# A fused decoder layer: wide value products, an earlier selection product, and a new order of the last expert tiles

## What was changed

Six edits. The value products take up to three neighbouring pairs of `Vbd` as moving operand (102 columns for 34; the 68 extra are written over by the following products, or not read). The selection products `s_x` by `onehot` wait for the first two query copies, no longer for all four. The constant columns of `Vbd` are written by GpSimd, and no longer by VectorE in `block_values`. The state sum of step 30 goes through GpSimd's sum of halves. After the loop, expert products, gate products and turns stand in another order, and `x2_turn` waits per tile. Tile 7's mixed output and projection get PSUM banks of their own, the residual is put into the projection's bank by an identity product, and its gelu is split in two halves; VectorE then takes moments and norm straight from PSUM.

```diff
             def mix_values(un):
...
                 for j in range(PAIRS):
-                    mm = pe.matmul(psA[:, 2, 34 * j:34 * (j + 1)], PT[:, j, :],
-                                   Vbd[:, (un // 2) * PAIRS + j, :, :], start=True, stop=True)
+                    g = (un // 2) * PAIRS + j
+                    w = min(3, B * PAIRS - g)
+                    mm = pe.matmul(psA[:, 2, 34 * j:34 * (j + w)], PT[:, j, :], Vbd[:, g:g + w, :, :], start=True, stop=True)
...
-            pe.wait_ge(qt_ok, 4)
+            pe.wait_ge(qt_ok, 2)
             for k in range(HC):
...
+            pe.wait_ge(qt_ok, 4)
             for b in range(B):
...
             def x2_turn(b):
-                pe.wait_ge(x2_ok, 2 * b + 2)
                 dst = x2_bank(b)
                 for q in range(2):
+                    pe.wait_ge(x2_ok, 2 * b + q + 1)
...
+        def mix_bank(t):
+            return X[:, 0:H] if t < 7 else psS[:, 1, 0:H]
+        def proj_bank(t):
+            return X[:, H:2 * H] if t < 7 else psS[:, 3, 0:H]
...
-                if on_dve(t) == E // 2 and t >= 1:
+                if t == 6:
                     pe.wait_ge(y3_ok, t)
+                if t == 7:
+                    pe.wait_ge(lg_ok, 4)
...
-            sum_direct(STEPS - 2)
+            sum_paired(STEPS - 2)
             sum_direct(STEPS - 1)
+            gated_sum(5, 2)
+            y_turns(3)
             expert_pair(5, 3)
-            y_turns(3)
-            gated_sum(5, 2)
             gated_sum(5, 3)
...
-            for q in range(4):
+            for q in range(3):
                 expert_pair(7, q)
             mixed_turn(6)
+            expert_pair(7, 3)
             mixed_proj(6)
+            pe.wait_ge(ge_ok, 28)
+            pe.wait_ge(x2b_ok, 4)
+            pe.matmul(proj_bank(7), ident, x2b[:, 7, :], start=True, stop=False)
             mixed_turn(7)
             mixed_proj(7)
...
-            for q in range(4):
+            for q in range(3):
                 gelu(7, q)
             copy_mixed(6)
+            act.wait_ge(ex_mm, E // 2 * NT)
+            act.wait_ge(pmix_mm, pe_mixes(5, 3))
+            for h in range(2):
+                act.activation(ge[31 % GE][:, h * H:(h + 1) * H], expert_bank(31)[:, h * H:(h + 1) * H], ACT.Gelu_apprx_tanh
+                               ).then_inc(ge_ok, 1)
             copy_mixed(7)
...
-                dve.tensor_copy(Vbd[:, :, :, HD:HD + 1],
-                                c[0:SC, C_VD:C_VD + 2].unsqueeze(1).unsqueeze(3).to_broadcast([SC, B * PAIRS, 2, 1])
-                                ).then_inc(vbd_ok, 1)
...
-            residual3(7)
-            norm3(7)
+            dve.wait_ge(ow_mm, 8)
+            moments(proj_bank(7), mv3[:, 7, :], mv3_ok)
+            norm3(7, proj_bank(7))
...
+            pool.wait_ge(L["pkC"], 16)
+            pool.tensor_copy(Vbd[:, :, :, HD:HD + 1],
+                             c[0:SC, C_VD:C_VD + 2].unsqueeze(1).unsqueeze(3).to_broadcast([SC, B * PAIRS, 2, 1])
+                             ).then_inc(weights_ok, 1)
...
-                if 1 <= s < STEPS - 1:
+                if s >= 1:
                     add_pair(s - 1)
```

More of the change, by code:

```diff
@@ L213, in decoder_layer @@
             sem(n) for n in ("mv2_ok", "mv3_ok", "ewh_ok", "ewl_ok", "ebh_ok", "ebl_ok", "top_ok"))
-        nm_ok, nm2_ok, nm3_ok, count_ok, late_ok = (sem(n) for n in ("nm_ok", "nm2_ok", "nm3_ok", "count_ok", "late_ok"))
+        nm_ok, nm2_ok, nm3_ok, count_ok, late_ok, weights_ok = (
+            sem(n) for n in ("nm_ok", "nm2_ok", "nm3_ok", "count_ok", "late_ok", "weights_ok"))
         stats_ok, stats2_ok = sem("stats_ok"), sem("stats2_ok")
@@ L590, in mixed_turn @@
                     if on_dve(t) == E // 2:
-                        mm = pe.transpose(X[:, m * P:(m + 1) * P], src, ident)
+                        mm = pe.transpose(mix_bank(t)[:, m * P:(m + 1) * P], src, ident)
                     else:
@@ L600, in mixed_proj @@
                 for m in range(HC):
-                    mm = pe.matmul(X[:, H:2 * H], cT[:, m, :], s_ow[:, m, :], start=m == 0, stop=m == HC - 1)
+                    mm = pe.matmul(proj_bank(t), cT[:, m, :], s_ow[:, m, :], start=m == 0 and t < 7, stop=m == HC - 1)
                 mm.then_inc(ow_mm, 1)
@@ L611, in _ @@
                     pe.wait_ge(bdk_ok, 2)
-                    pe.wait_ge(vbd_ok, 1)
+                    pe.wait_ge(vbd_ok, 2)
+                    pe.wait_ge(weights_ok, 1)
                     pe.wait_ge(ho_ok, 1)
@@ L860, in copy_mixed @@
                     act.wait_ge(wo_mm, NT)
-                act.copy(cT[:, :, :].rearrange("p m t -> p (m t)"), X[:, 0:H]).then_inc(cT_ok, 1)
+                act.copy(cT[:, :, :].rearrange("p m t -> p (m t)"), mix_bank(t)).then_inc(cT_ok, 1)
             for r in range(ITER):
@@ L1023, in block_values @@
                                       c[0:SC, C_VM:C_VM + 2].unsqueeze(1).unsqueeze(3).to_broadcast([SC, 2 * PAIRS, 2, HD]),
-                                      ALU.mult)
-                dve.tensor_copy(Vbd[:, :, :, HD:HD + 1],
-                                c[0:SC, C_VD:C_VD + 2].unsqueeze(1).unsqueeze(3).to_broadcast([SC, B * PAIRS, 2, 1])
-                                ).then_inc(vbd_ok, 1)
+                                      ALU.mult).then_inc(vbd_ok, 1)
             def scan(i):
@@ L1165, in mix @@
                     x_ = 2 * q + h
+                    if i == 31 and h == 1:
+                        dve.wait_ge(ge_ok, i + 2)
                     g, src = gates[:, t, x_:x_ + 1], ge[i % GE][:, h * H:(h + 1) * H]
@@ L1181, in residual3, with norm3 @@
                 moments(y3[:, t % 2, :], mv3[:, t, :], mv3_ok)
-            def norm3(t):
+            def norm3(t, src=None):
                 dve.wait_ge(rs3_ok, t + 1)
-                dve.tensor_scalar(fin[:, t, :], y3[:, t % 2, :], mv3[:, t, 0:1], rs3[:, t:t + 1], ALU.subtract,
+                dve.tensor_scalar(fin[:, t, :], y3[:, t % 2, :] if src is None else src, mv3[:, t, 0:1], rs3[:, t:t + 1], ALU.subtract,
                                   ALU.mult).then_inc(late_ok, 1)
```

## What the kernel has to compute

```python
x = layernorm(x + attn(x))          # B, S, H = 4, 256, 256; 16 heads; keys kept by importance, at most 52 slots
#   probs = softmax(q @ k.T / 4);  out = (probs @ v) @ Wo + bo
x = layernorm(x + ssm(ctx, x))      # 16 states, DI = 256: state = state * exp(d*A) + d*u*B;  y = sum_n state * C
#   y = (y + D*u) * silu(z), z = the attention output, normalised
x = layernorm(x + moe(x))
#   logits = x @ router_w + router_b; gates = the top 2 of the softmax, divided by their sum
#   out = (sum_e gates_e * gelu(x @ expert_w[e] + expert_b[e])) @ out_w + out_b
```

## The kernel as it stood

| | before |
|---|---|
| time, median of 3 runs | 266.66 us (266.64 to 267.76) |
| the profiled execution's own time | 265.24 us |
| its span in the profile | 263.4 us |
| busy: TensorE, VectorE, ScalarE, GpSimd | 225.9, 220.7, 157.6, 163.9 us |
| TensorE busy / VectorE busy, 60 to 160 us | 89.3 / 90.4 of 100 us |
| TensorE busy / VectorE busy, 188 to 228 us | 37.7 / 34.9 of 40 us |
| TensorE busy / VectorE busy, 239 to 254 us | 15.0 / 10.6 of 15 us |
| granted TensorE clock, 108 to 124 and 144 to 160 us | 0.83 and 0.89 |
| granted TensorE clock, 160 to 254 us | 1.00 |
| value products (line 419), all 128 | 16.9 us, 290 ns of one |
| GpSimd product sums (line 1324), all 30 | 39.2 us, 1306 ns of one |
| selection products (line 469), from 38.79 us | 4.30 us, after 2.07 us idle that the copies of `QT` ended |

### Its profile

One profiled execution on the slowest core, in us unless ns is written; L12 is line 12 of the kernel. 1 busy time (PEld: TensorE's weight loads), 2 busy tenths in 40 slices (PEclk: granted clock), 3 DMA queues, 4 the chain that ended last, 5 costly groups with the idle time before them and its releaser, 6 DMA issues.

```text
span 263.4 us, 3455 instructions
## 1 busy us (share of the span) xinstructions
PE 225.9 (86%) x1064; PEld 168.8 (64%) x1064; DVE 220.7 (84%) x404; ACT 157.6 (60%) x291; POOL 163.9 (62%) x152
## 2 busy tenths in 40 slices
PE   0897869997879999998998999978897999989972
PEld 0341339654466686876776897867685988877851
DVE  0399999999897898999968999999998599755863
ACT  2545698594593664767543666676677587524530
POOL 3337007979896977976993699684999178112002
PEclk9999886899799789788689799999999999999997
DMA  7990466374337363261525062304041500000001
GB/s 255 385 401 8 112 161 112 83 146 122 109 99 131 64 129 84 78 136 40 144 59 105 0 159 53 109 0 130 32 122 40 122 21 12 8 20 2 21 0 40
DMA packets 21244, 25.37 MB, mean 96 GB/s; under 512 B 1677, under 2 KB 19478, under 8 KB 20968
## 3 DMA queue, kind: packets, MB, share of 16 engines
q1 hardware_dynamic: 20328, 23.98, 34.2%
q10 hardware_dynamic: 898, 1.18, 1.3%
HBM read 23.96 MB, written 1.20 MB: 95 GB/s over the span
## 4 chain that ended last, share of the span: by engine, by line
PE 30%; DVE 17%; issue 5%; ACT 3%; POOL 2%; POOLq 0%; DVEq 0%; ACTq 0%
DVE psS L1033 5%; PE psA L555 3%; PE psA L556 3%; PE psA L562 3%; PE psS L382 3%; DVE prods L1042 3%; PE psS L601 2%; PE psS L575 2%; PE psA L419 2%; PE psA L553 2%; DVE s_wk L1170 2%; PE psS L528 1%; PE psS L374 1%; DVE s_wk L1168 1%; ACT L853 1%
## 5 line engine op out<-in xcount | busy, mean ns | idle before, releaser
L1314 POOL TENSOR_TENSOR dBu<-Bb,du 128x1024 f32<-128x1024 f32 x32 | 75.7, 2365 | 23.7 <-DVE psS L1033 22.6
L1033 DVE TENSOR_TENSOR_SCAN psS<-psS,dBu 128x512 f32<-128x512 f32 x64 | 78.0, 1220 | 2.2 <-ACT psS L709 2.1
L709 ACT ACTIVATE psS<-delta,aneg 128x256 f32<-128x256 f32 x128 | 55.1, 470 | 18.0 <-DVE prods L1042 16.9
L1042 DVE TENSOR_TENSOR prods<-psS,Cb 128x512 f32<-128x512 f32 x64 | 43.0, 673 | 0.0
L1324 POOL TENSOR_TENSOR psm<-prods 128x512 f32<-128x512 f32 x30 | 39.2, 1306 | 1.9 <-PE psS L382 1.9
L382 PE MATMUL psS<-psm,s_pkC 128*128 128x256 f32 x120 | 36.2, 432 | 0.8 <-POOL psm L1324 0.8
L382 PEld LDWEIGHTS psS<-psm,s_pkC 128*128 128x128 f32 x120 | 25.0, 220 | 6.0 <-issue 1.6
L1291 POOL TENSOR_SCALAR ve<-mv 128x1 f32<-128x1 f32 (+1 forms) x20 | 4.2, 210 | 39.3 <-DVE mv L1064 25.6
L555 PE MATMUL psA<-ew_hi,x2h 128*128 128x512 f32 x60 | 23.8, 397 | 0.0
L556 PE MATMUL psA<-ew_lo,x2h 128*128 128x512 f32 x60 | 23.6, 393 | 0.0
L562 PE MATMUL psA<-ew_hi,x2l 128*128 128x512 f32 x58 | 18.2, 395 | 0.0
(11 more groups left out here) (199 smaller groups left out, 475.0 us busy)
## 6 DMA issues: line engine op xcount, KB each, us to landing
Bb<-bc_rows SPq DMA_DIRECT2D x16, 512.0 KB, 7.0
Cb<-bc_rows SPq DMA_DIRECT2D x16, 512.0 KB, 5.4
prods<-in_ew SPq DMA_DIRECT2D x2, 512.0 KB, 8.2
s_xT<-in_xT SPq DMA_DIRECT2D x1, 1024.0 KB, 10.5
dBu<-in_ew SPq DMA_DIRECT2D x2, 512.0 KB, 11.3
s_x<-in_x SPq DMA_DIRECT2D x1, 1024.0 KB, 13.4
out<-th SPq DMA_DIRECT2D x8, 128.0 KB, 1.7
s_pkC<-in_pkC ACTq DMA_DIRECT2D x1, 577.5 KB, 4.3
```

The lines of the kernel that those rows point to most:

```text
L709: ins = act.activation(ring(i)[:, h * S:(h + 1) * S], delta[:, e, b * S:(b + 1) * S], ACT.Exp, scale=aneg[:, n:n + 1])
L1033: dve.tensor_tensor_scan(ring(i), ring(i), dBu[:, s % 2, j * 512:(j + 1) * 512], 0.0, ALU.mult, ALU.add).then_inc(scan_ok, 1)
L1042: dve.tensor_tensor(prods[:, s % 2, j * 512:(j + 1) * 512], ring(i), Cb[:, r % 2, (i % 4) * 512 % TOK:(i % 4) * 512 % TOK + 512], ALU.mult ...
L1314: pool.tensor_tensor(dBu[:, e, :].rearrange("p (j l) -> p j l", j=4), Bb[:, r % 2, :].rearrange("p (j l) -> p j l", j=4), du[:, e, b * S:( ...
```

## Expected

TensorE alone was taken to set the pace after the last scan, VectorE and TensorE together in the middle. Earlier expert block, end and middle gave 266.66 - 1.4 - 0.9 - 1.3 = 263.1 us, range 260.8 to 265.2.

## Timing with the edit

The edit cost 0.98% of the run time.

The change made the kernel slower: the median is 267.94 us (265.59 to 269.39, 20 runs) against 266.65 us before (263.12 to 274.66, 20 runs), and the ratio is 1.0098 with a 95% interval of 1.0067 to 1.0129. Every ratio here leaves out the executions over 1.5% above a kernel's fastest, so it can differ from the ratio of the medians. The profiled execution took 268.26 us, with a span of 266.5 us (before 265.24 and 263.4 us), so the two profiles lie 3.1 us apart, further than the medians (1.3 us).

What follows compares the result with a forecast made beforehand.

Steps and rivals of the forecast that it cites:

- the middle: Stretches where VectorE and TensorE share the limit: less TensorE lag and perhaps smaller clock dips, mostly swallowed by VectorE, 1.3 us.
- The wait in front of the selection products: In the middle: the selection products lose their 2.07 us wait, which should let TensorE lag less.
- The earlier start behind the last scan: Expert block at 239.00 us should start 1.4 us earlier, through one sum on GpSimd, reordered turns and waits per tile.
- The end of tile 7: At the end, tile 7's 0.66 us wait for tile 6's residual and a 0.42 us residual both go; 0.9 us counted.
- The wide products: Value products in the middle: extra columns should hide behind weight loads and TensorE lag less; part of the 1.3 us.
- The aside that a clock of 1.00 could give up to 3 us more: Outside the sum: were the wide products to raise the clock to 1.00, up to 3 us more could come back.
- The way named for a slower time: Extra columns not hidden: 128 cost some 60 ns more each, about 7 us on TensorE, half reaching the end; 268 us.

## Review

### Why the prediction was wrong

The forecast was 263.1 us (260.8 to 265.2) with 0.87 for faster. The kernel took 267.94 us, against 266.65 us before (ratio 1.0098).

The main cause is the move of the selection products in front of the last two query copies. They finish early and at 2.4 GHz, so TensorE stands idle for 2.81 us until ScalarE has copied the selected tokens. Behind this gap its clock falls to 1.2 GHz and stays there from 48 to about 67 us. The value projections take 2.04 us a batch where they took 1.11 us, VectorE waits 5.78 us to mask them, and the first score maximum of the attention comes 7.6 us late. With only this wait put back and the rest of the change kept, the kernel took 259.32 us; with only the move made to the kernel before, it took 271.68 us; with the gap filled by useless products, it took 258.65 us. Whether the fall needs the idle time itself, or only too little dense work around it, no run separates: in the 259.32 us kernel the clock also fell, inside the selection products and behind only 0.87 us of idle time, but it was back before the value projections.

Point by point:

- **The step that failed** was the middle, put as "the selection products, which lose their 2.07 us wait, should let TensorE lag less, and the clock may dip less", worth 1.3 us together with the wide value products. The wait in front of the selection products was real (2.07 us) and is gone, but nothing behind them could start sooner. The key products need ScalarE's copies of the selected tokens, and the last copy ended at 45.94 us before and at 46.28 us after, since ScalarE does them behind exponentials that wait for VectorE. The key products started at 46.36 and at 46.33 us. The idle time was not removed, it was moved to where nothing else filled it. The forecast looked at who ended the wait and not at what stood at the far end of the work. It also took the clock as something that could only improve.
- **The earlier start behind the last scan**, by one state sum through GpSimd, the new order of the turns and the waits per tile, was forecast at 1.4 us and came as 1.2 us (12.2 to 11.0 us from the last product with C to the expert block). What was left out is the gelu that the gate products now wait 0.69 us for.
- **The end of tile 7**, in PSUM banks of its own, was forecast at 0.9 us and came as 0.8 us (24.4 to 23.6 us from the expert block to the end). All five profiled kernels with the new end have 34.5 or 34.6 us behind the last product with C, and both without it 36.6 us. In the measured time this gain was not seen by itself: the kernel before with the new end alone had a ratio of 1.0008 (0.995 to 1.007).
- **The wide products** (102 columns for 34) were rightly seen as free: 275 ns at the median, against 278 ns for 34 columns. What they do for the clock was put too small in the sum, which gave them 1.3 us together with the selection move. The aside that a clock of 1.00 could give up to 3 us more was near the true size: with the gap filled, going from narrow to wide took the clock from 0.71 to 1.00 between 108 and 124 us, and the kernel from 262.25 to 258.65 us, 3.6 us. The changed kernel got only part of it, 2.4 us between the first and the last maximum, with dips still there (0.79 between 124 and 144 us); why they stayed is not shown. With the selection products back in their old place the kernel took 259.32 us, so without the move the time would have been below the forecast and its whole range.
- **The way named for a slower time**, that the extra columns are not hidden and give 268 us, did not come about. The measured 267.94 us lies near that figure by accident; the way that led there was not named.
- **The constant columns** of `Vbd` took VectorE 1.11 us in one copy in the kernel before, and 0.21 us in the two other profiles that have this copy. Now they take it none: GpSimd writes them at 26.3 us, in 0.49 us, long before they are needed. No run measured this edit by itself.

The Trainium skill, in "TensorE: Matmul & The Clock Gate", section "What's actually happening", says that a monitor sets the clock by how busy TensorE has recently been. The trace agrees for this fall: it follows the idle 2.81 us and stays away when they are filled. For the way back, the Trainium skill's table of the two states in the same section has the full clock return after sustained busy time. In the kernel before, the trace agrees: the clock was back at about 48 us, after TensorE had been shown busy at 0.50 from 42 us on. In the changed kernel TensorE is shown busy in all of 50 to 66 us and the clock stays at 0.50, so there the measurement says otherwise.

### What to carry to other kernels

Before a wait is taken away, follow the work behind it to its far end: if the next thing waits for another engine at a fixed time, the idle time only moves, and moved to a place where TensorE has nothing else it can cost the clock of all that follows (here 2.8 us idle turned into 7.6 us). Where such a gap cannot be closed, useless products into a free PSUM bank can be worth their time: three of them took 2.74 us and saved 9.3 us. Columns that do not lengthen a product (275 ns with 102, 278 ns with 34) can hold the clock up, which was worth 3.6 us here, so a change of a busy TensorE stage has to be read with the granted clock beside the busy time.

### What the runs showed of the hardware that was not expected

- A TensorE that is shown busy does not always get its clock back. In the changed kernel it was shown busy from 50 to 66 us, with fp32 products of 104 stationary columns and products of one row, and stayed at 1.2 GHz. The same work, begun at 2.4 GHz, stayed at 2.4 GHz (1.00 from 42 to 68 us with the gap filled). In the kernel before, the clock did come back, at about 48 us, after 6 us at 1.2 GHz with TensorE shown busy.
- Moving columns that are written over and never used raised the granted clock of the attention stage: from 92 to 108 and from 108 to 124 us it was 0.90 and 0.71 with 34 columns, and 1.00 in both with 102.
- A low clock costs less on work that has to wait for another engine anyway. With the selection products in their old place they took 5.31 us, most of it at the low clock, with no idle time behind them, and the first score maximum came at 62.1 us. In the changed kernel they took 3.67 us at full clock, and it came at 68.8 us. With full clock and the gap filled it came at 60.2 us.
